# Projections in fp32r parts, paced loads, contiguous FFN chunks and a second layer whose scores are made two times

## The chip, the cores and the metric

The kernel runs on the 8 cores of one Trainium2 chip, two dies of four cores. Each core computes one of 8 batch rows (128 tokens of 512 features) with its own copy of all weights, and no core talks to another. The metric is device time in microseconds of the slowest core.

## What is computed

```python
x = x + _L0_xattn_ref(_layernorm(x, axis=-1), ctx_4096, ctx_4096, mask_1x1xSxS2_bk0, ...)   # 32 query heads, 8 key heads of 128
x = x + _L0_ffn_ref(_layernorm(x, axis=-1), gate_t, up_t, down_t, gate_s, up_s, down_s)      # 512 -> 1792 -> 512, integer weights
x = x + _L1_xattn_ref(_layernorm(x, axis=-1), ctx_4096, mask_Bx1x4096_ff1, ...)              # 8 heads of 8, four patches of 128
x = x + _L1_ffn_ref(_layernorm(x, axis=-1), W, bias, A, Bf, coeffs, scales)                  # 512 -> 512, W plus a rank-256 update
```

The first attention is `softmax(30*tanh(q k / 30 / sqrt(128)))` with rotary positions on q and k and a mask, and it reads 20 weight tiles of 1,048,576 bytes. The FFN is `down(silu(gate(x)) * up(x))`. The second attention works on the transposed picture: its patches are the four 128-wide column parts of a row, its heads have 8 channels, its output passes a gelu.

## The kernel before

Everything is written out by hand: each engine has its own instruction list, and semaphores order them. SP issues most loads, POOL issues the FFN weights.

**Weights of the first attention.** `TILES` lists 20 tiles (q, k, v, o; 128 x 2048 floats each). They go through a ring of `RING` = 3 slots; SP's `tile(n)` waits until tile n-3 is released. A q, k or v tile is split: ACT's `first_part` copies it to fp32r (`split_hi`, two halves), DVE's `second_part` makes the rest (`split_lo`), and `project` (L756) runs 12 fp32r matmuls of 128x512 on them: hi by hi, lo by hi, hi by lo. Only k0 goes in as plain fp32, in 4 matmuls, which the records show as 8. o tiles are always plain fp32 (`output`, L811).

**Loop over the 8 key heads.** For each g, TensorE runs `queries(g+1)` (L756), `attend(g)` (L792), most of `output(g-1)` (L811), `turn` (L771), `turn_outputs` (L800), the last of `output(g-1)`, and `scores(g+1)` (L779). ACT does tanh, exp and copies, DVE the rotary products, masks and normalising. POOL issues the FFN loads in steps (`LOADS_OF_STEP`), and ACT sums the squares of each FFN chunk (L370).

**Flag.** The FFN has a quick fp32r way and an exact way for large integers. DVE tests the largest sum of squares once all 12 chunks have been squared, TensorE spreads the flag, and every core takes the quick way here. So the norm ahead of the FFN comes after the last chunk has landed and been squared. `keep_warm` (L740) issues transposes whose results nobody reads; 30 of them stand here.

**FFN.** Four chunks of 512, 512, 512 and 256 columns: gate and up (L901), scaling on DVE, silu on ACT, a transpose (L917), fp32r parts, and `contract` (L886) of chunk c-2. At its end x is updated and normalised again.

**Second layer.** `merge` (L949) builds the last FFN's weight from its rank-256 update. `queries1` and `keys1` (L959, L960) are fp32. Their results are stacked three times over 32 rows in fp32r, so `head_scores` (L972) runs one pass of 32-row matmuls, four for each head. DVE takes the largest of each row (L673), ACT makes the exp in four pieces for each head (L461), TensorE transposes the weights (L983), DVE copies them (L683), and `head_outputs` (L990) adds up all heads. Then come a division, gelu, `wo1` (L1015), the fourth norm, four transposes, a split into fp32r and 12 matmuls (L1027), and the result (L720), which SP stores.

Of the kernel before, what the change touches and what calls it, by code (L numbers as in the profile page):

```python
# [3 lines left out]

# [29 lines left out]
WHOLE = 2048.0  # L34
# [4 lines left out]
HG, GROUPS = 4, 2  # L39
NO_KEY = 1e9 * 8 ** 0.5  # L40
# [5 lines left out]
TILES = [("q", 0), ("k", 0), ("v", 0), ("q", 1), ("q", 2), ("k", 1), ("o", 0), ("q", 3), ("v", 1), ("o", 1)]  # L46
# [4 lines left out]
RING = 3  # L51

SPLIT = [t for t in TILES if t[0] in "qv" or t == ("k", 1)]
M = {t: n for n, t in enumerate(SPLIT)}

ROPES = [("q", 0), ("k", 0), ("q", 1), ("q", 2), ("k", 1)] + [("q", g) for g in range(3, NKV)]
# [3 lines left out]
def build(nc, io, out):  # L60
    with ExitStack() as ctx:
# [4 lines left out]
        x = sb("x", [P, D])  # L66
        ident, ones = sb("ident", [P, P]), sb("ones", [P, P])
        minus_half = sb("minus_half", [P, 1])
        cos, sin = sb("cos", [P, DH]), sb("sin", [P, DH])
        cos_q, sin_q = sb("cos_q", [P, DH]), sb("sin_q", [P, DH])  # L70
        mask_t, mask_q = sb("mask_t", [P, S], U8), sb("mask_q", [P, S], U8)
        allowed, empty, seen_q, keep = sb("allowed", [P, S]), sb("empty", [P, S]), sb("seen_q", [P, S]), sb("keep", [P, 1])
        stats, mv, rstd = sb("stats", [P, 6]), sb("mv", [P, 2]), sb("rstd", [P, 1])
        xn = sb("xn", [P, D])
        xnT_s = [sb(f"xnT_{n}", [P, KT, S], F32R) for n in ("hi", "lo")]
        ctxT = sb("ctxT", [P, KT, S])
        ctxT_s = [sb(f"ctxT_{n}", [P, KT, S], F32R) for n in ("hi", "lo")]
        ring = sb("ring", [P, RING, KT * W])
        split = [sb(f"split_{n}", [P, 2, KT * W], F32R) for n in ("hi", "lo")]
# [4 lines left out]
        prob = sb("prob", [P, 2, G, S])  # L84
        o_inv, o_sb = sb("o_inv", [P, 2, G // 2]), sb("o_sb", [P, 2, G // 2, DH])
        oT = sb("oT", [P, 2, G, S])
        gate, up, down = sb("gate", [P, KT * FF], F32R), sb("up", [P, KT * FF], F32R), sb("down", [P, FFT, D], F32R)
        hT = [part[:, 0, 0:2 * W].rearrange("p (c t s) -> p c t s", c=2, s=S) for part in split]
        squares, sums = sb("squares", [P, KT * W], BF16), sb("sums", [P, 3 * len(CHUNKS)])
        large_any, large = sb("large_any", [P, 1]), sb("large", [P, 1])  # L90
        flag = sb("flag", [1, 1], I32)
        down_s = sb("down_s", [P, D])
        warm = sb("warm", [P, 1])
        ctx1, wqk1, wv1 = sb("ctx1", [P, D]), sb("wqk1", [P, 2 * GROUPS, P]), sb("wv1", [P, E1])
        qk_const, bv1 = sb("qk_const", [P, 8]), sb("bv1", [P, E1])
        v1 = sb("v1", [P, NP, H1, DH1])
        key_mask, seen = sb("key_mask", [P, D]), sb("seen", [P, D])
        sums1, sums1_inv = sb("sums1", [P, H1 * NP]), sb("sums1_inv", [P, H1 * NP])
        top1, shift1, o1_inv = sb("top1", [P, 2, NP]), sb("shift1", [P, 2, NP]), sb("o1_inv", [P, NP, H1, DH1])
        wo1, bo1 = sb("wo1", [E1, P]), sb("bo1", [P, 1])  # L100
# [5 lines left out]
        EXTRAS = {"gate_s": len(TILES) - 3, "up_s": len(TILES) - 2, "w1": len(TILES) - 1}  # L106
        gate_s, up_s = slot(EXTRAS["gate_s"])[:, 0:FF], slot(EXTRAS["up_s"])[:, 0:FF]
        w1 = slot(EXTRAS["w1"]).rearrange("p (k n) -> p k n", k=KT)
        lora_a, lora_b = oT[:].rearrange("p t h s -> p t (h s)"), v_aug[:].rearrange("p g c -> p (g c)")[:, 0:RT * D].rearrange("p (t n) -> p t n", t=RT)

        flat = lambda t: t.rearrange("p h s -> p (h s)")
        gated, silu = [flat(qT[:, n]) for n in range(2)], [flat(prob[:, n]) for n in range(2)]
        upped, hidden, ffn_out = flat(rope_a[:]), flat(rope_b[:]), flat(turned[:])

        q1, k1 = [flat(kT[:, n * G:(n + 1) * G]) for n in range(GROUPS)], [flat(ctxT[:]), flat(rope_b[:])]
        q1_hi, k1_hi = flat(xnT_s[0][:]), flat(xnT_s[1][:])
        q1_stack, k1_stack = [[flat(t[:, n]) for n in range(GROUPS)] for t in hT]

        WIDE = H1 * (E1 + DH1)
# [3 lines left out]
        y1, result = flat(rope_a[:]), flat(turned[:])  # L123

        w1_hi, w1_lo = down[:, 0:KT, :], down[:, KT:2 * KT, :]
        gelu1 = ctx1[0:E1, :]
        inv1, o1 = flat(kT[0:E1, 0:G]), flat(kT[0:E1, G:2 * G])

        exact = [flat(kT[:, n * G:(n + 1) * G]) for n in range(2)]
# [968 lines left out]
```

## Time and profile before

| | us |
|---|---|
| median of 3 runs, slowest core | 196.62 (196.62 to 199.13) |
| profiled execution, span of the slowest core (core 3) | 201.8 |
| spans of the 8 cores in it | 193.4 to 201.8 |
| busy on core 3: PE, DVE, ACT, POOL | 187.2, 100.2, 94.2, 27.5 |

### The profile page before, as it was taken

Reading aid. Unit: us, or ns where it says so; the run is one execution under the profiler, and the core shown is the slowest. Engines: PE = TensorE matmul, PEld = TensorE weight load, DVE = VectorE, ACT = ScalarE, POOL = GpSimd, SP = SyncE. Lnnn points to the kernel's source line nnn. Section 1 sums busy time; section 2 is a strip of 40 time slices with the busy share of each in tenths; the row PEclk is TensorE's granted clock in tenths of the full one; section 3 lists DMA queues with packets and bytes.
Section 4 is the critical chain, followed back from the end, with each engine's and each line's share of the span. In section 5 each row is a group of like instructions: output and inputs, shape, how many; then the busy total and the mean of one; then the engine's idle time right before and its main releaser. Section 6 shows DMA issues by size and latency. Waiting matters only on the chain.

```text
span 201.8 us, 2264 instructions; the slowest of 8 cores (193.4 to 201.8 us)
## 1 busy us (share of the span) xinstructions
PE 187.2 (93%) x800; PEld 132.7 (66%) x800; DVE 100.2 (50%) x171; ACT 94.2 (47%) x177; POOL 27.5 (14%) x44
## 2 busy tenths in 40 slices
PE   6768989899799999999999989999999979999993
PEld 6643867685484675757585547988885448777392
DVE  1192682792490643927171114255436577266671
ACT  2323174701991835659582874122150468268220
POOL 2100000212213030121304001007051000000040
PEclk9996788888888888888888888888888885589999
DMA  6899677299699999999999987950000000000001
GB/s 117 251 312 337 219 247 229 80 308 383 185 313 308 287 352 334 334 326 352 294 299 365 327 247 201 365 182 3 0 0 0 0 3 0 3 0 3 0 0 52
DMA packets 7869, 38.46 MB, mean 191 GB/s; under 512 B 1776, under 2 KB 2096, under 8 KB 4016
## 3 DMA queue, kind: packets, MB, share of 16 engines
q1 hardware_dynamic: 6128, 27.27, 40.3%
q0 software_dynamic: 1728, 11.01, 18.7%
q8 instruction: 8, 0.13, 0.3%
q14 instruction: 5, 0.04, 0.1%
HBM read 38.02 MB, written 0.26 MB: 190 GB/s over the span
## 4 chain that ended last, share of the span: by engine, by line
PE 82%; DMA 11%; DVE 2%; SPq 2%; ACT 1%; issue 1%; DVEq 0%
PE bank L811 17%; PE bank L756 15%; PE pair L740 6%; DMA ring<-in_wk 6%; DMA ring<-in_wo 5%; PE bank L990 5%; PE bank L779 4%; PE pair L901 4%; PE bank L901 4%; PE bank L886 4%; PE pair L792 3%; PE bank L983 3%; PE bank L949 3%; PE bank L800 2%; PE bank L771 2%; PE bank L1027 1%
## 5 line engine op out<-in xcount | busy, mean ns | idle before, releaser
L504 DVE TENSOR_TENSOR split_lo<-ring,split_hi 128x1024 fp32r<-128x1024 f32 x22 | 26.1, 1225 | 24.4 <-ACT split_hi L379 24.4
L811 PE MATMUL bank<-ring,oT 128*128 128x512 f32 x64 | 36.2, 702 | 0.5 <-DMA ring<-in_wo 0.5
L379 ACT ACTIVATE split_hi<-ring 128x1024 fp32r<-128x1024 f32 x22 | 22.0, 1048 | 15.7 <-DMA ring<-in_wq 9.9
L740 PE MATMUL pair<-ident 128*128 128x128 f32 x142 | 20.6, 308 | 1.7 <-POOL ident L259 1.7
L740 PEld LDWEIGHTS pair<-ident 128*128 128x128 f32 x142 | 19.2, 160 | 4.3 <-issue 2.5
L811 PEld LDWEIGHTS bank<-ring,oT 128*128 128x128 f32 x64 | 13.1, 222 | 12.6 <-issue 11.8
L274 POOL TENSOR_TENSOR turned<-rope_a,rope_b 128x512 f32<-128x512 f32 x7 | 8.9, 1266 | 56.6 <-DVE rope_b L530 52.6
L338 ACT ACTIVATE qT<-bank 128x512 f32<-128x512 f32 x8 | 4.8, 595 | 25.2 <-PE bank L771 25.2
L756 PE MATMUL bank<-split_hi,xnT_hi 128*128 128x512 f32 x32 | 12.7, 524 | 1.7 <-DVE xnT_lo L508 1.7
L779 PE MATMUL bank<-qT,kT 128*128 128x512 f32 x16 | 10.1, 721 | 1.7 <-ACT qT L338 1.0
L756 PEld LDWEIGHTS bank<-split_hi,xnT_hi 128*128 128x128 f32 x32 | 6.9, 217 | 6.4 <-issue 3.6
L792 PEld LDWEIGHTS pair<-v_aug,prob 128*128 128x128 f32 x64 | 9.9, 222 | 1.2 <-issue 0.6
L543 DVE TENSOR_TENSOR prob<-prob,allowed 128x512 f32<-128x512 f32 x8 | 5.5, 692 | 10.0 <-ACT prob L351 10.0
L990 PE MATMUL bank<-qT,ring 128*64 128x128 f32 x64 | 10.5, 316 | 0.0
L792 PE MATMUL pair<-v_aug,prob 128*128 128x129 f32 x64 | 9.9, 307 | 0.0
L756 PE MATMUL bank<-split_hi,xnT_lo 128*128 128x512 f32 x32 | 9.6, 428 | 0.0
L756 PE MATMUL bank<-split_lo,xnT_hi 128*128 128x512 f32 x32 | 9.6, 428 | 0.0
L265 POOL TENSOR_SCALAR rstd<-mv 128x1 f32<-128x1 f32 x4 | 0.9, 228 | 61.4 <-DVE mv L494 61.4
L683 DVE COPY qT<-bank 128x512 f32<-128x512 f32 x8 | 5.5, 690 | 7.3 <-PE bank L983 7.2
L528 DVE TENSOR_TENSOR rope_a<-bank,cos_q 128x512 f32<-128x512 f32 x8 | 5.5, 689 | 7.3 <-PE bank L756 7.3
L771 PEld LDWEIGHTS bank<-ident,turned 128*128 128x128 f32 x40 | 5.6, 157 | 5.3 <-issue 4.0
L990 PEld LDWEIGHTS bank<-qT,ring 128*64 128x64 f32 x64 | 8.2, 158 | 1.2 <-issue 0.9
(163 smaller groups left out, 330.6 us busy)
## 6 DMA issues: line engine op xcount, KB each, us to landing
ring<-in_wq SPq DMA_DIRECT2D x8, 1024.0 KB, 9.2
ring<-in_wo SPq DMA_DIRECT2D x8, 1024.0 KB, 10.6
gate<-in_gate POOLq DMA_DIRECT2D x3, 1024.0 KB, 10.6
up<-in_up POOLq DMA_DIRECT2D x3, 1024.0 KB, 11.0
down<-in_down POOLq DMA_DIRECT2D x3, 1024.0 KB, 10.7
ring<-in_wk SPq DMA_DIRECT2D x2, 1024.0 KB, 8.4
ring<-in_wv SPq DMA_DIRECT2D x2, 1024.0 KB, 11.3
ring<-in_w SPq DMA_DIRECT2D x1, 1024.0 KB, 6.8
```

Source lines behind the costliest of these rows:

```text
L274: nc.gpsimd.tensor_tensor(turned[:], rope_a[:], rope_b[:], ALU.add).then_inc(rope_add, 1)
L379: nc.scalar.activation(split[0][:, m % 2, half], ring[:, n % RING, half], ACT.Copy).then_inc(split_hi, 1)
L504: nc.vector.tensor_tensor(split[1][:, m % 2, half], ring[:, n % RING, half], split[0][:, m % 2, half].bitcast(F32), ALU.subtract).then_inc ...
L740: nc.tensor.transpose(bank[4][:, 0:P], ident[:], ident[:])
L756: last = nc.tensor.matmul(dst, stationary[:, k, :], moving[:, k, :], start=(n == 0 and k == 0), stop=(n == len(passes) - 1 and k == KT - 1))
L771: last = nc.tensor.transpose(t_ps[:, h * S:(h + 1) * S], turned[:, h, :], ident[:])
L779: nc.tensor.matmul(s_ps, kT[:, g, :], qT[:, g % 2].rearrange("p h s -> p (h s)"), start=True, stop=True).then_inc(s_mm, 1)
L792: last = nc.tensor.matmul(o_ps[:, b, j * OA:(j + 1) * OA], prob[:, g % 2, h, :], v_aug[:, g, :], start=True, stop=True)
L811: last = nc.tensor.matmul(y_ps, oT[:, g % 2, h, :], w[:, h, :], start=(g == 0 and h == 0), stop=(g == NKV - 1 and h == G - 1))
L886: mm = nc.tensor.matmul(dst[:, 0:w], part.bitcast(F32) if general else part, weight, start=(first and m == 0), stop=(last and m == 1))
L901: last = nc.tensor.matmul(dst[:, 0:w], xnT_s[m][:, k, :], part_of(name, c)[:, k * w:(k + 1) * w], start=(m == 0 and k == 0), stop=(m == 1 ...
L990: last = nc.tensor.matmul(o1_ps[0:E1, p * P:(p + 1) * P], v1_wide[p][:, E1 * u:E1 * (u + 1)], pT1[u % 2][:, p, :], start=False, stop=(u == ...
```

## The change

- **Order and form of the first projections.** k0 comes first, in four contiguous pieces with a semaphore each; q0 and v0 in two. All three go in as plain fp32 (`WHOLE`), without the split. The norm's transposes and q0's turn sit between their halves. The norm before q is reduced to subtracting the mean; 1/std goes into the rotary tables.
- **Paced loads.** `DEEP` = 6 slots while the memory of the `down` weights is free (`deep` lies under it); SP and POOL then wait for tiles to free it. FFN chunks are issued one for each step, three in the last, three behind the norm. x is loaded by ACT's queue, the rotary tables and masks in one DMA. `gate`, `up` and `down` chunks are each one contiguous block of DRAM. `up_s` becomes a 128x14 table, applied per partition behind the hidden transpose; the 896 KB broadcast of it goes away.
- **Squares behind the activations.** Five chunks are squared in the attention loop, six among the FFN's activations, and the last is tested by magnitude on DVE. The FFN always runs the quick way; the flag is read behind it, and the exact way would run in addition. DVE, ACT and TensorE now read the flag and branch.
- **Norms in column parts.** The norm ahead of the FFN subtracts the mean in two column halves, and 1/std enters at the gate's and up's scaling. x enters the residual by a matmul with the identity. `contract` writes two column sides, the first finished earlier, and each is scaled, added and measured by itself. The last norm's mean and 1/std come behind the last products, through column sums of the weight (`column_sums`).
- **Second layer.** q and k stay plain fp32 (9 of 32 rows used). `scores1` runs over heads inside a patch, so neighbours in the queue use different 32-row strips; DVE takes row maxima; `scores2` computes the scores transposed, subtracts the maxima by a second set of 16 matmuls, and ACT's exp of a whole head writes what the outputs need. There is no transpose of weights. `group_outputs` writes four 32-column strips. `keep_warm` is gone from this layer. The whole of it is emitted inside a branch of TensorE.

```diff
-TILES = [("q", 0), ("k", 0), ("v", 0), ("q", 1), ("q", 2), ("k", 1), ("o", 0), ("q", 3), ("v", 1), ("o", 1)]
+TILES = [("k", 0), ("q", 0), ("v", 0), ("q", 1), ("q", 2), ("k", 1), ("o", 0), ("q", 3), ("v", 1), ("o", 1)]
...
+DEEP = 2 * RING
+WHOLE_RING = 3 * DEEP
+
+WHOLE = [("k", 0), ("q", 0), ("v", 0)]
+PARTS = [4, 2, 2]
+SPLIT = [t for t in TILES if t[0] in "qkv" and t not in WHOLE]
 M = {t: n for n, t in enumerate(SPLIT)}
 
...
+        LOADS = [("gate", 0), ("up", 0), ("gate", 1), ("up", 1), ("gate", 2), ("up", 2), ("down", 0), ("gate", 3), ("up", 3), ("down", 1), ("down", 3), ("down", 2)]
+        LOADS_OF_STEP = [0, 1, 1, 1, 1, 1, 1, 3]
+        CHECKS_OF_STEP = [0, 0, 1, 1, 1, 1, 1, 0]
+        CHECKS_OF_CHUNK = [[[5], [6], []], [[], [], [7]], [[], [8], [10, 9]], [[], [], []]]
...
+            return io[name][P * KT * c0:P * KT * (c0 + w)].rearrange("(p n) -> p n", p=P)
...
+                if n >= DEEP:
+                    released(n - DEEP if n < WHOLE_RING + RING else n - RING)
...
             sp.dma_start(ctxT[:], io["ctx_t"]).then_inc(ctx_in, 16)
-            for n in range(1, RING):
+            parts(0)
+            sp.dma_start(early[:, D:], io["tables"]).then_inc(tables_in, 16)
...
+                if TILES[n] == ("o", NKV - 3):
+                    sp.wait_ge(tile_used, AT["v", 1] + 1)
+                    sp.dma_start(cs[:], io["lora_cs"]).then_inc(cs_in, 16)
+                    for t in range(RT):
+                        sp.dma_start(lora_b[t], io["lora_b"][t]).then_inc(lora_b_in, 16)
+                    for t in range(RT):
+                        sp.dma_start(lora_a[t], io["lora_a"][t]).then_inc(lora_a_in, 16)
...
+            sp.wait_ge(tile_used, len(TILES))
+            sp.wait_ge(w_in["up"][LAST_CHUNK], 16)
+            sp.dma_start(w1, io["w1"]).then_inc(w1_in, 16)
+            sp.wait_ge(w_in["down"][2], 16)
+            sp.dma_start(down_s[:], spread(io["down_s"], D)).then_inc(down_s_in, 16)
...
+                    if name == "down" and c < DEEP - RING:
+
+                        pool.wait_ge(tile_used, WHOLE_RING - RING + c + 1)
...
+                feed_forward_weights(LOADS_OF_STEP[g] if g < NKV - 1 else 0)
...
+                    pool.wait_ge(tile_used, AT["o", NKV - 3] + 1)
+                    feed_forward_weights(LOADS_OF_STEP[g])
             rstd_of(1)
+            feed_forward_weights(len(LOADS) - loaded[0])
...
+                for t in range(w // P):
+                    f = c0 // P + t
+                    nc.scalar.activation(hT[0][:, c % 2, t, :], ht_ps[c % 2][:, t * S:(t + 1) * S], ACT.Copy, scale=up_s[:, f:f + 1]).then_inc(ffn.h_hi, 1)
...
+            def activations(ffn):
+                for c in range(len(CHUNKS)):
+                    early, mid, behind = CHECKS_OF_CHUNK[c] if not ffn.general else ([], [], [])
+                    for n in early:
+                        sum_squares(n)
+                    silu_of(ffn, c)
+                    for n in mid:
+                        sum_squares(n)
+                    if c:
+                        hidden_hi(ffn, c - 1)
+                    if c < len(CHUNKS) - 1:
+                        for n in behind:
+                            sum_squares(n)
+                hidden_hi(ffn, len(CHUNKS) - 1)
+                for n in behind:
+                    sum_squares(n)
+
+            activations(fast)
...
+                nc.scalar.activation(pT1[u], sc_ps[u].rearrange("p (a i) -> p a i", a=NP), ACT.Exp, scale=DH1 ** -0.5).then_inc(p1_out, 1)
...
+                    for side in SIDES:
+                        nc.vector.tensor_scalar(xn[:, side], rows[:, side], mv[:, 0:1], None, ALU.subtract).then_inc(ln_xn, 1)
...
+                nc.vector.tensor_reduce(sums[:, len(LOADS) - 1 + n:len(LOADS) + n], src, AX.X, ALU.max, apply_absolute_value=True).then_inc(largest, 1)
...
+            for n, side in enumerate(SIDES):
+                dve.wait_ge(fast.y2_mm, n + 1)
+                nc.vector.tensor_tensor(ffn_out[:, side], y2_ps[n], down_s[:, side], ALU.mult).then_inc(y2_scaled, 1)
+                dve.wait_ge(y2_scaled, n + 1)
+                dve.wait_ge(x_done, 1)
+                nc.vector.tensor_tensor(x[:, side], x[:, side], ffn_out[:, side], ALU.add).then_inc(x_done, 1)
+                dve.wait_ge(x_done, n + 2)
+                nc.vector.bn_stats(stats[:, n, :], x[:, side]).then_inc(ln_stat, 1)
...
+                nc.vector.tensor_reduce(tops[g][:, 32 * h:32 * h + NP], sc_ps[u].rearrange("p (a j) -> p a j", a=NP), AX.X, ALU.max).then_inc(top_done, 1)
...
+            nc.vector.scalar_tensor_tensor(result, z_ps, rstd[:], xn[:], ALU.mult, ALU.add).then_inc(z_done, 1)
...
             keep_warm(20)
-            pe.wait_ge(x_lo, 1)
+            pe.wait_ge(ctx_in, 16)
+            project("k", 0, kv_ps, between=lambda: transpose_rows(s_ps))
+            pe.wait_ge(x_full, 1)
...
+            project("v", 0, kv_ps, between=lambda: turn(R["q", 0]))
...
+            merge(0)
+            transpose_halves()
+            keep_warm(2)
...
+                    contract_side(LAST - 1, 0, range(KT))
+                    contract_side(LAST - 1, 1, range(KT // 2))
+                    contract_side(LAST, 0, range(KT // 2)).then_inc(ffn.y2_mm, 1)
+                    contract_side(LAST - 1, 1, range(KT // 2, KT))
+                    contract_side(LAST, 1, range(KT // 2)).then_inc(ffn.y2_mm, 1)
...
+                def scores1(g):
+
+                    pe.wait_ge(q1_out, g + 1)
+                    pe.wait_ge(k1_full, g + 1)
+                    if g:
+                        pe.wait_ge(merge_out, 2)
+                    for p in range(NP):
+                        cut = slice(p * P, (p + 1) * P)
+                        for h in range(HG):
+                            rows = slice(32 * h, 32 * (h + 1))
+                            mm = nc.tensor.matmul(sc_ps[HG * g + h][:, cut], q1[g][rows, cut], k1[g][rows, cut], start=True, stop=True)
+                            if p == NP - 1:
+                                mm.then_inc(s1_mm, 1)
...
+                def scores2(g):
+
+                    pe.wait_ge(tops_out, g + 1)
+                    pe.wait_ge(row_set, NP)
+                    for shifting in range(2):
+                        for p in range(NP):
+                            cut = slice(p * P, (p + 1) * P)
+                            for h in range(HG):
+                                rows = slice(32 * h, 32 * (h + 1))
+                                stationary, moving = (minus_row[p][rows, :], tops_rows[g][rows, :]) if shifting else (k1[g][rows, cut], q1[g][rows, cut])
+                                mm = nc.tensor.matmul(sc_ps[HG * g + h][:, cut], stationary, moving, start=(not shifting and p == 0), stop=(shifting == 1 and p == NP - 1))
+                                if shifting and p == NP - 1:
+                                    mm.then_inc(s2_mm, 1)
...
+                    for p in range(NP):
+                        for h in range(HG):
+                            last = nc.tensor.matmul(o1_ps[COLS * h:COLS * (h + 1), p * P:(p + 1) * P], v1_cols[:, p, HG * g + h, :], pT1[HG * g + h][:, p, :],
+                                                    start=(g == 0 and p == 0), stop=(g == GROUPS - 1 and p == NP - 1))
...
+                queries1(1)
+                scores1(1)
+                turn_tops(0)
+                scores2(0)
+                turn_tops(1)
+                scores2(1)
+                group_outputs(0)
+                merge(3)
+                group_outputs(1)
...
+                for k in range(KT):
+                    last = nc.tensor.matmul(y1T_ps[:, k * S:(k + 1) * S], gelu1[:, k * P:(k + 1) * P], wo1[:], start=False, stop=(k == KT - 1))
+                last.then_inc(y1T_mm, 1)
+                nc.tensor.matmul(y1_ps, wo1[:], gelu1, start=False, stop=True).then_inc(y1_mm, 1)
```

## Rows read from the trace of the kernel before

**Rows 1.** The cores view: span and mean granted TensorE clock of two cores.
```profile
core 3: 201.8 us, clock 0.827
core 4: 197.8 us, clock 0.928
```

**Rows 2.** Chain of work that ended last, core 3 (start us, us, what).
```profile
15.98 5.77 PE bank L756 x8
...
27.46 6.32 PE bank L756 x24
...
78.11 1.05 PE bank L811 x2
79.17 1.05 PE bank L779 x2
80.22 3.15 PE bank L756 x12
83.37 1.06 PE pair L792 x8
84.43 3.15 PE bank L811 x6
87.59 0.52 PE bank L771 x4
88.11 0.52 PE bank L800 x4
...
117.74 5.26 PE bank L811 x10
...
128.72 2.10 PE bank L901 x8
...
152.67 4.20 PE bank L949 x8
...
198.69 0.69 DVE turned L720
```

**Rows 3.** Windows of core 3: engines' busy us (instructions), granted clock, DMA share, GB/s.
```profile
0.00:38.00 38.00, 30.45 (x133) 22.80 (x134) 19.84 (x35) 14.50 (x18) 3.04 (x13) 0.86 0.75 227
38.00:120.00 82.00, 79.50 (x289) 52.31 (x288) 38.21 (x60) 49.02 (x65) 14.10 (x17) 0.81 0.96 312
```

**Rows 4.** DMA view of core 3: total; then the load of x, KB, us to landing.
```profile
DMA packets 7869, 38.46 MB, mean 191 GB/s; under 512 B 1776, under 2 KB 2096, under 8 KB 4016
...
x<-in_x SPq DMA_DIRECT2D x1, 256.0 KB, 3.0
```

**Rows 5.** Chain of work that ended last, core 4: last load, FFN, first scores.
```profile
103.48 16.41 DMA down<-in_down
...
119.91 1.16 ACT squares L370 x2
...
127.24 2.37 PE bank L901 x8
...
157.57 0.27 PE bank L972 x2
...
158.17 0.00 PE pair L972
```

**Rows 6.** The same chain of core 4, later: second layer's heads at two clocks.
```profile
166.95 1.04 PE pair L972 x4
...
171.98 1.90 PE bank L990 x8
...
177.08 1.02 PE bank L990 x8
```

**Rows 7.** Timeline of core 3, second layer (start, us, engine line op, idle before).
```profile
156.15 0.55 DVE L497 TENSOR_SCALAR xn<-x,mv,rstd 128x512 f32<-128x512 f32 x1 [0.42 <-POOL rstd L267]
...
163.89 0.69 DVE L673 TENSOR_REDUCE top<-bank 128x4 f32<-128x512 f32 x1 [1.24 <-PE pair L972]
...
183.79 1.28 ACT L476 ACT_TABLE_LOAD   x1
...
194.91 0.60 ACT L486 ACTIVATE xnT_hi<-bank 128x512 fp32r<-128x512 f32 x1 [1.29 <-PE bank L734]
```

More of the change, by code:

```diff
@@ L3 @@
 from contextlib import ExitStack
+from dataclasses import dataclass
 import concourse.bass as bass
@@ L170, in build @@
+        AHEAD = [[1, 2], [3, 4]] + [[m] for m in range(5, len(SPLIT))]
         AHEAD += [[]] * (NKV - len(AHEAD))
@@ L858, in _ @@
                     turn(R["q", g + 1])
+                if g == NKV - 1:
+                    output(g - 1, range(G - 2, G - 1))
                 turn_outputs(g)
@@ new lines, in _, with products @@
+            merge(0)
+            transpose_halves()
+            keep_warm(2)
+            def products(ffn, dst, rows, n, first, last):
+                name, c, k, w = PIECES[n]
+                pe.wait_ge(piece_in[n % 2], 16 * (n // 2 + 1))
+                weight = exact[n % 2][:, 0:w]
+                for t, side in zip(dst, [slice(0, w)] if len(dst) == 1 else SIDES):
+                    for m, part in enumerate(rows):
+                        mm = nc.tensor.matmul(t[:, 0:side.stop - side.start], part.bitcast(F32), weight[:, side], start=(first and m == 0), stop=(last and m == 1))
+                mm.then_inc(USED[n][0], 1)
@@ new lines, in into @@
+            def into(ffn, name, c, dst):
+                n = PIECES.index((name, c, 0, CHUNKS[c][1]))
+                if ffn.general:
+                    for k in range(KT):
+                        products(ffn, [dst], [part[:, k, :] for part in xnT_s], n + k, k == 0, k == KT - 1)
+                else:
+                    pe.wait_ge(w_in[name][c], 16)
+                    w = CHUNKS[c][1]
+                    for m, ready in enumerate((x_out, x_lo)):
+                        for k in range(KT):
+                            if k % (KT // 2) == 0 and (name, c) == ("gate", 0):
+                                pe.wait_ge(ready, 2 + k // (KT // 2))
+                            last = nc.tensor.matmul(dst[:, 0:w], xnT_s[m][:, k, :], part_of(name, c)[:, k * w:(k + 1) * w], start=(m == 0 and k == 0), stop=(m == 1 and k == KT - 1))
+                    last.then_inc(ffn.gate_mm if name == "gate" else ffn.up_mm, 1)
@@ L938, in _ @@
-            with pe.If(large_integers > 0):
-                feed_forward(general=True)
-            with pe.Else():
-                feed_forward(general=False)
-            def merge(k):
-                pe.wait_ge(extra_in[3], 16)
-                pe.wait_ge(lora_set, RT)
-                for t in range(RT):
-                    last = nc.tensor.matmul(merge_ps[k], lora_a[:, t, k * P:(k + 1) * P], lora_b[:, t, :], start=(t == 0), stop=(t == RT - 1))
-                last.then_inc(merge_mm, 1)
@@ L1021, in _ @@
-            keep_warm(8)
-            pe.wait_ge(x_out, 3)
-            products = [(xnT_s[0], w1_hi, w_hi_done), (xnT_s[1], w1_hi, x_lo), (xnT_s[0], w1_lo, w_lo_done)]
-            for n, (rows, weight, ready) in enumerate(products):
-                for k in range(KT):
-                    pe.wait_ge(ready, 3 if ready is x_lo else k + 1)
-                    last = nc.tensor.matmul(bank[5], rows[:, k, :], weight[:, k, :], start=(n == 0 and k == 0), stop=(n == len(products) - 1 and k == KT - 1))
```

925 lines of the change are left out of this document (495 added, 430 removed).

## The prediction

> **What bounds the kernel now.** I read the cores first. Core 3 is the slowest and had a mean granted clock of 0.827, core 4 is 4.0 us shorter at 0.928 [rows 1]. They are bound by different things, so I followed the chain that ended last on both.
>
> On core 3 it is TensorE. One round of the key-head loop stands in the chain as 1.05, 1.05, 3.15, 1.06, 3.15, 0.52 and 0.52 us without a gap: last output, scores, queries, attend, outputs and the two turns, 10.5 us in all [rows 2]. In the window from 38 to 120 us PE is busy 79.5 of 82 us at clock 0.81 [rows 3]. Ahead of it, PE is busy 30.45 of 38 us, and the DMA moves 227 GB/s against 312 later [rows 3]: the early loads do not use what the engines can give. Cut into stages, core 3 reads so [rows 2]:
>
> - start to the first queries of the loop: the 24 matmuls at 27.46 are v0's 12 and the 12 of queries(1), so the loop begins at 27.46 + 3.15 = 30.6
> - loop, to 117.74 + 5.26 = 123.0: 92.4 us
> - norm, flag and idle transposes to the first gate matmul at 128.72: 5.7 us
> - FFN to 152.67: 24.0 us
> - second layer to the result at 198.69 + 0.69 = 199.4: 46.7 us
> - store and end: 2.4 us. Sum 201.8.
>
> On core 4 the chain is held by loads. The last FFN chunk takes from 103.48 to 119.89 to come, its squares are on the path at 119.91, and the FFN begins at 127.24 [rows 5]. There TensorE has been done with the loop before the flag can be made.
>
> In the second layer both cores run part of the time at the lower level of 1.2 GHz: four fp32 output matmuls (8 records) take 1.90 us at 171.98 and 1.02 us at 177.08 [rows 6].
>
> **The change, part by part, on core 3.**
>
> *First projections and loads.* k0, q0 and v0 lose the split, so nothing of ACT and DVE stands between landing and use; in exchange q0 and v0 become plain fp32, 4 matmuls for 12 parts. k0's four took 5.77 us while its load was still coming [rows 2]; in the loop one such matmul (2 records) takes 1.05, so four cost 4.2 us against 3.15 split: +1.05 us each for q0 and v0, ahead of the loop and under the loads. What sets the loop's start is then the load of q1, the tile behind x, ctx, k0, tables, q0 and v0: 4.9 MB. At 312 GB/s [rows 3] that is 15.7 us, plus some 2.3 us for issue and first landing (a 256 KB load lands in 3.0 us [rows 4], 0.8 of which is its transfer), plus 1 us for the first half of its split: 19.0. Bounds: 15.7 + 1 without any latency, and at the early rate of 227 GB/s [rows 3] 21.6 + 3.3 = 24.9. I take 19.0, since six slots let SP issue seven tiles without a wait, where three held it back. Gain 11.6 us.
>
> *Loop.* TensorE's work there: eight times attend, outputs and turn of outputs, 1.06 + 4.20 + 0.52; seven times queries, scores and turn, 3.15 + 1.05 + 0.52; k1 and v1, 3.15 each and k1's turn 0.52 [rows 2]: 46.2 + 33.0 + 6.8 = 86.1 us. Before, the loop took 92.4, so 6.3 were stalls and the second layer's values, which leave it. With deeper prefetch I leave 2.5 us of stalls: 88.6. Bounds: 86.1 and 92.4. ACT loses seven of its twelve chunk squares here, so nothing queues behind them; the five that stay sit at the end of a step as before. Do the loads keep up? Up to the last o tile they are 20 tiles, six FFN chunks, rank factors and small ones, 29 MB, at 312 GB/s 93 us plus 2.3: 95, against 107.6 for the loop's end. They do on this core.
>
> *Norm and flag.* The flag no longer stands ahead. Left are stats and mean on DVE, half a subtraction, two transposes, a half copy, while merge(0) fills TensorE (2.1 us, half of the 4.20 for four products in merge(0) and merge(1) before [rows 2]). I take 3.0 instead of 5.7; bounds 2.1 (merge alone) and 5.7.
>
> *FFN.* The same columns in fp32r; contract's matmuls become twice as many of half the width, which costs nothing as long as a weight load hides below 256 columns. DVE loses one of four operations per chunk. ACT gets six squares; they lie behind silu, in the time TensorE needs for gate and up of the next chunk (4.2 us). Their danger is the load: down1 and down3 are issued only when the loop ends, and ACT waits for them ahead of silu(3). 34 MB have to be in by then, 111 us; it is needed at about 107.6 + 3 + 12 = 122. Covered here. Cost 24.0, unchanged; bounds 23 and 27.
>
> *Second layer.* From the last FFN matmul, at full clock: scaling, sum, statistics of the second side at half width, then mean and 1/std: xn is ready after 3.6 us (before: 156.15 + 0.55 - 152.67 = 4.0 [rows 2, 7]). Two v adds, one merge sum and keys1(0) on DVE 2.2, keys1(1) 0.9, scores1(0) 0.9: 7.6. Then DVE bounds: a key product 0.7 and eight row maxima at 0.69 [rows 7]: 13.8. Turn and copy of the maxima 0.55, scores2(1) 1.9: 16.2. Four whole-head exps at 0.6, the time of a 512-wide ACT copy [rows 7]: 18.7. Table load 1.28 [rows 7] with its dummy, copy of the outputs 0.6: 20.8. Transposes, division, gelu, transposes, mask: 2.9. y1 twice and a column sum 2.1, 12 fp32r products 2.6, result 0.8: 29.2. That rests on the 32-row and 32-column matmuls overlapping fourfold. The row that bears on it: 16 one-pass matmuls of four heads took 0.61 us from 157.57 to 158.18 [rows 5], while four of one head took 1.04 at half clock [rows 6], 0.52 at full; four times that would be 2.1. So they overlap 3.4-fold. No row shows fp32 doing it, nor column strips. With all of TensorE's work behind xn at 1.2 GHz, 11 us more: 40. The layer has long waits for DVE and no idle transposes now, and before it fell to 1.2 GHz in this layer even with them, then rose again [rows 6]. I take 34, between the two.
>
> The Trainium skill (TensorEngine Tiling (Array Packing), PSUM Bottleneck) warns that packing speeds up TensorE but not the reading of PSUM, which then can become the bound. This trace agrees as far as it goes: the row maxima are the longest run in my walk. The skill (TensorE: Matmul & The Clock Gate, Part 3) gives a measured 3.07-fold gain for four 32-row tiles of 512 columns; by that, the 128 packed matmuls here would be an estimated 10.6 us of TensorE instead of 8.2, and the total 2 us longer at most.
>
> *Sum.* 19.0 + 88.6 + 3.0 + 24.0 + 34.0 + 2.4 = 171.0 us, against 201.8 for the profiled execution. The median of the runs is 196.62, 0.974 of that span; 171.0 x 0.974 = 166.6, so 167.
>
> **A check on core 4's kind.** Where the clock is full, the loads decide. All but the last 0.9 MB must be in before down2 is tested: 38.46 - 0.92 (the up scale) - 0.9 = 36.6 MB [rows 4], 117 us at 312 GB/s plus 2.3. Then the test, chunk 3 and the last contraction, some 6 us, the layer and the end: 119.6 + 6 + 34 + 2.4 = 162, by 0.974 158. So this kind of core is next in line, 9 us behind.
>
> **Rivals.**
>
> *Full clock on all cores.* Then 158. For it: core 4 ran at 0.928 [rows 1]. Against it: TensorE will be denser, and the slower cores were dense. Chance 0.17.
>
> *The early loads do not get denser.* Eight cores load at once, and 227 GB/s may be contention, not issue. The loop then begins at 24.9: 171.0 + 5.9 = 176.9, by 0.974 172. Chance 0.13. For it: several narrow early DMAs share the engines. Against it: 312 came with the same tiles and eight cores.
>
> *New waits.* Squares hold silu(3) or the flag's read and branch stand ahead of the last scaling (FFN 27), and the second layer stays at 1.2 GHz (40): 171.0 + 9 = 180, by 0.974 175. Chance 0.15.
>
> *Packing fails: slower.* The second layer has 32 + 64 + 32 = 128 small fp32 matmuls; if they run one behind the other at 0.255 us (1.02 for four [rows 6]), they take 32.6 us instead of 8.2, and at half clock, 0.475 each, 60.8 instead of 15.2. That adds 24.4 or 45.6: 195.4 or 216.6, by 0.974 190 or 211. It decides from about 35 us more, that is 0.35 us for each. For it: no row for fp32 or column strips. Against it: the 3.4-fold overlap in rows 5, and a dense TensorE tends to the full clock. Chance 0.06.
>
> **How the numbers follow.** The forecast has 0.49, at 160 to 173. Full clock, thin loads and new waits add 0.45, from 156 to 180. The range 156 to 180 leaves out packing and the ends, some 0.15. This kernel's runs can tell about 2% from no change. Slower by over 2% (above 200.6) needs the packing to fail at half clock: 0.03. Within 2% (192.7 to 200.6): a failure in part, 0.03. Faster: 0.94.
>
> **What would show it.** In the profile after: queries(1) at about 19 us with over 300 GB/s in the first 38; the loop's end near 108 on a core at clock 0.81; the first gate matmul 3 us behind it and no squares in front; FFN 24 us; from its last matmul to the result 34 us, with scores1 as 16 matmuls in about 1 us (full clock). Wrong would be: waits for down chunks on ACT or DVE in the FFN, TensorE running one small matmul after the other, or a loop in which TensorE waits for the ring.

## The result, and the profile after

| | before | after | forecast |
|---|---|---|---|
| median of 6 runs | 198.11 us (196.62 to 199.13) | 160.86 us (159.89 to 180.08) | 167.0, range 156 to 180 |
| ratio, 95% interval | | 0.8114, 0.806 to 0.8168 | 0.85 |
| profiled execution | 201.8 | 162.5 | 171.0 |

The change makes the kernel 19% faster. The ratio rests on the four executions of 159.89 to 160.88 us; of the other two, one took 180.08, with a granted clock of 0.832 on two neighbouring cores (4 and 5) that took 178.2 and 178.1 us beside 156 to 158 on the six others, and one is the profiled execution, 164.27, in which core 2 is 3.7 us above the next core.

The cores view after. Core 2 is the slowest, and I set it beside core 5, whose TensorE waits for no load in the FFN.

```profile
core 2: 162.5 us, clock 0.978
core 5: 156.9 us, clock 1.000
```

The windows view of core 2 (engines' busy us, granted clock, DMA share, GB/s).

```profile
0.00:38.00 38.00, 32.94 (x129) 21.18 (x130) 22.54 (x43) 15.94 (x21) 3.12 (x12) 1.00 0.93 302
38.00:100.00 62.00, 61.50 (x258) 39.06 (x256) 34.11 (x51) 36.47 (x51) 17.43 (x21) 1.00 1.01 314
100.00:120.00 20.00, 16.03 (x66) 12.77 (x65) 6.02 (x12) 10.37 (x22) 6.34 (x13) 0.83 0.83 265
```

Against [rows 3]: the early loads move 302 GB/s where 227 did, and TensorE is busy 61.5 of 62 us, now at clock 1.00 for 0.81. The DMA share of 1.01 beside it says that both are full.

The chain of core 2: q0's load and projection, the first queries of the loop, one loop round, the late scales, the FFN's end, then the second layer.

```profile
3.53 8.42 DMA ring<-in_first
...
12.08 3.67 PE bank L908 x8
...
22.07 2.78 PE bank L908 x12
...
60.26 0.86 PE bank L961 x2
61.12 0.86 PE bank L931 x2
61.98 2.74 PE bank L908 x12
64.73 0.89 PE pair L944 x8
65.62 2.58 PE bank L961 x6
68.20 0.44 PE bank L923 x4
68.64 0.44 PE bank L952 x4
...
75.93 33.47 DMA up_s<-in_up_s
...
109.49 0.76 DVE qT L737
...
129.24 0.84 PE pair L1125 x8
...
136.39 0.31 PE bank L1149 x2
...
137.50 1.07 PE bank L1132 x2
...
139.33 1.17 PE bank L1149 x32
...
143.84 2.07 PE bank L1168 x64
...
148.83 1.01 PE pair L1178 x32
...
159.28 0.75 DVE turned L856
```

One round is 8.8 us, for 10.5 in [rows 2]: the same work at full clock. The FFN is the one stage that grew: its first scaling starts at 109.49, after `up_s`, a load of 7 KB that took 33 us to come. The timeline of core 2 shows that TensorE had begun 9 us before, stood still for 3.72 us once two chunks were ahead, and was slow behind that wait:

```profile
100.51 1.17 PE L1045 MATMUL bank<-gate,xnT_hi 128*128 128x512 f32 x4 [0.25 <-ACT xnT_hi L507]
...
111.81 1.11 PE L1063 MATMUL bank<-ident,rope_b 128*128 128x128 f32 x4 [3.72 <-DVE rope_b L745]
112.58 2.06 PE L1045 MATMUL bank<-gate,xnT_hi 128*128 128x512 f32 x4
```

Such a group of four takes 1.08 us further on in the same core's FFN, and the granted clock between 111.8 and 118.0 us is 0.51. So the late scales cost core 2 twice: 3.7 us of waiting and an estimated 3 us at the lower level, together the 6.7 us by which its FFN is longer than core 5's.

The DMA view (KB each, us to landing) of core 2: the scales are the slowest loads of all.

```profile
gate_s<-in_gate_s SPq DMA_DIRECT2D x1, 896.0 KB, 32.4
...
up_s<-in_up_s SPq DMA_DIRECT2D x1, 7.0 KB, 33.5
```

On seven cores the end of the FFN came 4 to 7 us earlier, at 122.3 to 125.3. The chain of core 3 goes through the last down chunk and a small load that SP issues behind it:

```profile
100.82 16.73 DMA down<-in_down
...
118.89 6.38 DMA bv<-in_bv
125.31 1.10 PE pair L1125 x8
```

That of core 5 has no load in this stretch:

```profile
101.67 2.08 PE bank L1045 x8
...
123.65 0.84 PE pair L1125 x8
```

Stage by stage, by the same cuts as the forecast:

| stage, us | before, core 3 | forecast | after, core 2 | after, core 5 |
|---|---|---|---|---|
| start to queries(1) | 30.6 | 19.0 | 22.1 | |
| loop | 92.4 | 88.6 | 75.9 | |
| norm and flag | 5.7 | 3.0 | 2.5 | 101.7 in all up to here |
| FFN | 24.0 | 24.0 | 28.7 | 22.0 |
| second layer | 46.7 | 34.0 | 30.8 | |
| store and end | 2.4 | 2.4 | 2.5 | |
| sum | 201.8 | 171.0 | 162.5 | 156.9 |

### The profile page after: what moved, and what is told of

Same layout as the page of the kernel before. It is cut to its first block, busy times and chain, and to the rows that moved or that the text cites. A ratio compares the mean times of both kernels' runs of the same rounds, so it can differ in the third digit from the quotient of the medians.

```text
span 162.5 us, 2326 instructions; the slowest of 8 cores (155.5 to 162.5 us)
## 1 busy us (share of the span) xinstructions
PE 148.0 (91%) x856; PEld 100.5 (62%) x856; DVE 89.2 (55%) x162; ACT 81.5 (50%) x127; POOL 31.9 (20%) x52
## 4 chain that ended last, share of the span: by engine, by line
PE 56%; DMA 26%; DVE 8%; SPq 5%; issue 2%; ACT 1%; DVEq 0%
DMA up_s<-in_up_s 21%; PE bank L908 16%; PE bank L961 8%; DMA ring<-in_first 5%; PE bank L931 3%; PE bank L1168 2%; PE pair L944 2%; SPq L297 2%; PE bank L1015 2%; PE bank L1045 2%; PE bank L923 2%; PE bank L1082 2%; PE pair L1045 2%; PE bank L952 1%; DVE sums L724 1%
## 5 line engine op out<-in xcount | busy, mean ns | idle before, releaser
L961 PE MATMUL bank<-deep,oT 128*128 128x512 f32 x32 | 15.0, 593 | 0.0
L961 PE MATMUL bank<-ring,oT 128*128 128x512 f32 x32 | 15.0, 595 | 0.0
L610 DVE TENSOR_TENSOR split_lo<-deep,split_hi 128x1024 fp32r<-128x1024 f32 x10 | 12.3, 1269 | 4.1 <-ACT split_hi L467 4.1
L610 DVE TENSOR_TENSOR split_lo<-ring,split_hi 128x1024 fp32r<-128x1024 f32 x8 | 11.5, 1476 | 0.0
L467 ACT ACTIVATE split_hi<-deep 128x1024 fp32r<-128x1024 f32 x10 | 10.0, 1046 | 0.4 <-DMA deep<-in_wq 0.4
L908 PE MATMUL bank<-ring,ctxT 128*128 128x512 f32 x16 | 7.9, 604 | 1.3 <-DMA ring<-in_first 1.3
L467 ACT ACTIVATE split_hi<-ring 128x1024 fp32r<-128x1024 f32 x8 | 8.0, 1048 | 1.5 <-DMA ring<-in_wq 1.5
L961 PEld LDWEIGHTS bank<-ring,oT 128*128 128x128 f32 x32 | 5.6, 190 | 5.1 <-issue 4.4
L436 ACT ACTIVATE prob<-bank 128x512 f32<-128x512 f32 x8 | 4.7, 593 | 7.3 <-PE bank L931 7.3
L961 PEld LDWEIGHTS bank<-deep,oT 128*128 128x128 f32 x32 | 5.5, 190 | 3.9 <-issue 3.8
```

The lines of the kernel that those rows point to most:

```text
L467: nc.scalar.activation(split[0][:, m % 2, HALVES[i]], tile_at(n)[:, HALVES[i]], ACT.Copy).then_inc(split_hi, 1)
L610: nc.vector.tensor_tensor(split[1][:, m % 2, half], tile_at(n)[:, half], split[0][:, m % 2, half].bitcast(F32), ALU.subtract).then_inc(spl ...
L908: last = nc.tensor.matmul(dst, stationary[:, k, :], moving[:, k, :], start=(n == 0 and k == 0), stop=(n == len(passes) - 1 and k == KT - 1))
L961: last = nc.tensor.matmul(y_ps, oT[:, g % 2, h, :], w[:, h, :], start=False, stop=(g == NKV - 1 and h == G - 1))
```

## The experiments

### The packed loops of the second layer, taken out of turn

The loops of `scores1`, `scores2` and the group outputs are turned round, so that neighbouring matmuls use the same strip of the array. The 128 matmuls are the same.

```diff
-                    for p in range(NP):
-                        for h in range(HG):
+                    for h in range(HG):
+                        for p in range(NP):
```

> The changed kernel with the loops of the three packed products of the second layer turned: all four patches of a head, then the next head, so neighbours in the queue use the same 32-row or 32-column strip. The same 128 fp32 matmuls. Theory that neighbours in different strips overlap: the 16 matmuls of one scores step grow from 1.17 us to about 4 x 4 x 0.22 = 3.5, the 32 of the second scores from 2.1 to 7, the outputs from 1.0 to 3.5; with the second group's share of it on the path about 10 to 17 us more, 171 to 178. The first head's maxima can begin earlier, which gives back up to 2. Rival: TensorE reorders or overlaps regardless of the order in the queue (the kernel before overlapped heads issued one after the other); then 161.

Measured: 184.5 us (183.98 to 185.06), ratio to before 0.9257 (0.9192 to 0.9322): 23.6 us more than the change as made, or 22.6 by the two ratios to before, as this was another chip. That is also more than the 10 to 17 us expected, which counted no loss of clock. Its chain on core 6, and windows of the same core:

```profile
133.09 1.30 PE bank L1149 x13
...
135.83 1.07 PE bank L1132 x2
...
137.67 4.29 PE bank L1149 x32
...
152.72 9.21 PE bank L1168 x64
...
168.15 2.39 PE pair L1178 x32
```

```profile
133.00:137.60 4.60, 3.89 (x35) 2.92 (x34) 3.24 (x5) 0.89 (x2) 0.17 (x1) 1.00 0.02 4
137.60:142.00 4.40, 4.33 (x33) 4.11 (x33) 2.08 (x4) 0.01 (x1) 0.00 (x0) 0.62 0.00 0
...
152.70:162.00 9.30, 9.28 (x65) 9.06 (x66) 1.77 (x3) 1.82 (x4) 0.00 (x0) 0.50 0.01 2
```

Two effects have to be kept apart. At clock 1.00 the 16 matmuls of `scores1(0)` take 2.74 us (133.09 to 135.83), packed 1.11 (136.39 to 137.50 on core 2 after), and the last 16 of the outputs 2.39 against 1.01: packing is worth 2.4 to 2.5-fold.

The 3.7 to 4.5-fold of the other rows (4.29 to 1.17, 9.21 to 2.07) holds a clock of 0.50 to 0.62 as well. It fell in a stretch in which TensorE was busy 4.33 of 4.40 us, and between 150 and 160 us it was 0.50 on all eight cores. A wait of 0.8 us stands ahead of that stretch here, and one of the same length stands there in the packed kernel, which kept 1.00.

So packing of fp32, by rows and by columns, is shown to work; undone, it costs more than the 15.9 us that the whole second layer gained. The forecast's rival priced a failure at 24.4 us or more. That 23.6 comes near it is chance: 24.4 stands for 0.255 us a matmul at full clock throughout, where the runs show 0.17 (2.74 for 16) at 1.00 and 0.29 (9.21 for 32) at 0.50.

The Trainium skill (TensorE: Matmul & The Clock Gate, Part 3) gives 3.07-fold for four 32-row tiles of 512 columns. With fp32 matmuls of 128 columns the runs here show less, 2.5-fold, where the clock is equal.

### The ring with three slots

`DEEP` is set to `RING`, so SP runs three tiles ahead instead of six. The memory `deep` under the `down` weights goes with it, so the down chunks wait for no tile.

```diff
-DEEP = 2 * RING
+DEEP = RING
```

> The changed kernel with three ring slots instead of six; all else as it is, down chunks wait for no tile. Theory that the deep ring keeps the loads dense: the loop's queries and outputs wait for their tiles, the early 38 us fall from about 300 to 230 to 260 GB/s, and the loop ends 5 to 12 us later: 166 to 173. Rival: paced FFN loads and the contiguous first tiles alone do it, and the last loads still land in time: 161 to 163.

Measured: 176.58 us (175.34 to 178.81), 15.7 more than after (199.0 for before on this chip, so 0.887 of it for 0.811), and more than the 166 to 173 expected. Core 4, windows, then its chain:

```profile
0.00:38.00 38.00, 32.48 (x127) 21.09 (x128) 21.64 (x41) 14.38 (x20) 3.11 (x12) 1.00 0.77 242
38.00:100.00 62.00, 55.08 (x222) 35.34 (x220) 30.85 (x45) 33.14 (x45) 14.36 (x15) 0.94 0.91 295
```

```profile
20.99 8.08 DMA ring<-in_wk
...
42.74 13.03 DMA ring<-in_wq
```

On the eight cores the early rate is 242 to 264 GB/s, for 299 to 306 with six slots, and the later one 293 to 314, for 309 to 334. So the thin early loads of before were due to how far ahead SP could issue, not to eight cores loading at once: that rival is refuted. The forecast counted this as a gain at the start only; here the loss goes on through the loop, where TensorE waits for its tiles (busy 55.08 of 62 us, and at 0.94).

### Strided chunks, and loads in a bunch

First, the FFN chunks are laid out in DRAM as before, so that the rows of a chunk lie apart and not one behind the other; second, `LOADS_OF_STEP` asks for the chunks in bunches.

```diff
-            return io[name][P * KT * c0:P * KT * (c0 + w)].rearrange("(p n) -> p n", p=P)
+            return whole[:, KT * c0:KT * (c0 + w)]
```

> The changed kernel with the FFN weights laid out in DRAM as before, so that a chunk's 128 rows of 8 KB lie 28 KB apart instead of one behind the other. Theory: the pieces are 8 KB both ways, the rate stays 310 to 330 GB/s and the time 160 to 161.5. Rival: a contiguous megabyte is read faster; then the windows from 38 to 100 us show 3 to 8 per cent fewer GB/s, down2 lands later, and the time is 162 to 165.

```diff
-        LOADS_OF_STEP = [0, 1, 1, 1, 1, 1, 1, 3]
+        LOADS_OF_STEP = [0, 2, 2, 2, 0, 0, 0, 3]
```

> The changed kernel with the six FFN chunks of the loop issued two each in steps 1 to 3 instead of one each in steps 1 to 6; the last six stay. Theory that pacing matters: three megabytes come ahead of ring tiles between 28 and 55 us, 3 us for each, and TensorE waits for q or o tiles there; the loop ends 2 to 6 us later: 163 to 167. Rival: six slots hold enough tiles in advance, so the order among loads does not matter as long as the total does: 160 to 161.5.

Measured: 160.42 and 161.37 us, ratios 0.8066 (0.7904 to 0.8227) and 0.8185 (0.8002 to 0.8369), with 315 to 329 and 322 to 327 GB/s between 38 and 100 us on the eight cores. Neither differs from the change as made within these intervals of 2%: contiguous chunks and the pace of their loads carry nothing that could be measured, and the theory of 163 to 167 us for the bunched loads missed.

### Before, with the gap filled; before, without the down test

24 transposes are put into the kernel before, where TensorE waits at the start of the second layer's heads.

```diff
+            for _ in range(24):
+                nc.tensor.transpose(bank[1][:, 0:P], ident[:], ident[:])
```

> The kernel before with 24 transposes that nobody reads between the first four heads' scores of the second layer and the first turn of weights, where TensorE stands idle for 1.3 to 2.8 us while DVE and ACT work on the first head. Theory: the fall to 1.2 GHz that every core shows behind this gap for some 12 us comes from the idle time; filled, the clock stays at 2.4 GHz, four output matmuls take 1.0 us throughout instead of 1.9, and the layer becomes bound by ACT's 2.7 us for each head: 4 to 6 us faster than before, 192 to 194. Rival: the clock falls because of the work in that stage, 32-row matmuls and transposes, with or without a gap; then 197 to 199.

Measured: 194.19 us (192.14 to 201.27), before on the same chip 198.09. Windows of core 2, and one head of its chain:

```profile
155.00:165.00 10.00, 10.00 (x86) 8.05 (x84) 8.35 (x18) 8.00 (x41) 0.00 (x0) 1.00 0.01 2
165.00:180.00 15.00, 15.00 (x89) 9.84 (x87) 9.79 (x19) 9.11 (x33) 0.00 (x0) 1.00 0.01 2
```

```profile
164.22 1.02 PE bank L990 x8
```

The head that took 1.90 us in [rows 6] takes 1.02. The 1.2 GHz stretch of before was caused by the gap ahead of it; useless work in the gap removes it. It cost 3 to 4 us: 3.9 by the medians, 3.0 by the median span of the cores above clock 0.9 (188.4 for 191.4).

In the other run the down chunks are left out of the large-integer test of before, so it no longer waits for the last load.

```diff
-            checks = LOADS
+            checks = LOADS[0:8]
```

> The kernel before without the four down chunks in the test for large integers: this part of the test is left out. Theory that on a core at full clock the norm waits for the last chunk's landing and square: the FFN begins where TensorE ends the loop, and 2 to 4 us go: 194 to 196.5. Rival: the contraction then waits for the same chunk, or the loop's end itself is set by the loads, and nothing is gained: 197 to 199. Either way it bounds what taking the flag off the path can give by itself.

Measured: 194.21 us (189.79 to 197.28) against 198.09, and 186.6 for 191.4 by the median span of the cores above clock 0.9. The test's place ahead of the FFN cost 4 to 5 us: the first gate matmul comes at 116.2 to 121.9 on the eight cores, where the profile of before has 122.6 to 128.7 (127.24 in [rows 5]).

### The late scales

The wait on `up_s` is the one new wait in the profile after. First both scales are moved ahead, `gate_s` before the last two output tiles; then the small loads of the second layer too.

```diff
             sp.dma_start(early[:, D:], io["tables"]).then_inc(tables_in, 16)
+            sp.dma_start(up_s[:], io["up_s"]).then_inc(up_s_in, 16)
...
+                    sp.wait_ge(tile_used, AT["q", NKV - 2] + 1)
+                    sp.dma_start(gate_s[:, 0:FF], spread(io["gate_s"], FF)).then_inc(gate_s_in, 16)
```

> The changed kernel with the load of the up scales (7 KB) issued right behind the tables and the broadcast of the gate scales issued behind the rank factors, ahead of the last two o tiles. Theory: six of eight cores wait 2.2 to 8.3 us for the up scales at the first gate scaling, because this tiny load is the last in a queue that six slots keep full; TensorE runs up to two chunks ahead, so a wait above some 4 us moves the FFN's end. Then the wait goes to 0, the slowest core loses 1 to 4 us: 157 to 159 us against 160.9. Rival: the FFN is held anyway by the last down chunk and its test, and the layer behind it by the small loads issued after that chunk; then the wait vanishes and the time stays at 160 to 161.

> As before this one, and the five small loads of the second layer (context, value weights, their bias, query and key weights, output weights; 0.6 MB) are issued ahead of the wait for the loop's end instead of behind the last down chunk. Theory: on a core whose TensorE is done early (core 3 reached the second layer through a load of the value bias that landed at 125.3 us) this wait is the last one; with both gone the second layer starts at the FFN's end and the time is 155 to 157. Rival: the last down chunk and its test on DVE (landing near 117.6, then 2.3 us of maxima ahead of the last hidden part) set the end; then it is within 1 us of the kernel with the scales alone.

Measured: 164.3 us, ratio 0.8238 (0.8169 to 0.8308), and 164.49, ratio 0.8217 (0.8124 to 0.8309). No core waits for scales, and neither kernel is faster; both are above what even the rival of the first expected, 160 to 161. The chain of core 1 in the first of them says why:

```profile
77.34 20.62 DMA ring<-in_wo
```

0.9 MB were put ahead of the last output tile; it came later, and the FFN began at 101.5 to 104.6 instead of 100.1 to 101.7. The wait moved from behind the loop into it. (Part of this shift can be the chip: on a third one the unchanged kernel began its FFN at 100.4 to 102.8.)

So next only the 7 KB of `up_s` move, and beside that run two edits of the test of the down chunk's magnitudes, and the change as made once more, all on one chip.

> The changed kernel once more, unaltered, beside the three edits of it. Every theory: 160 to 161.5 us, as measured (160.86).

> Only the scales of the up projection (7 KB) are loaded early, behind the tables; those of the gate stay where they are. In the changed kernel's profile up_s lands 1.5 us (core 0) to 2.2 us (core 2) after gate_s, and the first gate scaling waits for both. Theory (the scales' landing sets the start of the FFN's VectorE work): that wait shrinks by 1.5 to 2.2 us on the cores that wait 3 to 8 us, the time is 159 to 160.9. Rival (the last down chunk's landing sets the end on most cores): no change within 0.5 us, 160.3 to 161.3.

```diff
-                if c == LAST and not ffn.general:
-                    magnitude(1)
-                    squared_magnitudes()
...
-            magnitude(0)
             hidden_rows(fast, LAST)
```

> The magnitude test of the second layer's down projection, two sums on VectorE of 1.12 and 1.14 us, is left out with its flag (so large integers are not treated in that layer; everything else is computed). Theory (the VectorE work between the last scaling and the last matmul of the down projection lies on the path that sets the end): 1.5 to 2.5 us less, 158.4 to 159.4. Rival (it lies beside the wait for the last down chunk): no change, 160.3 to 161.3.

```diff
-                    flag_of_all()
                     contract_side(LAST - 1, 0, range(KT))
...
                     contract_side(LAST, 1, range(KT // 2)).then_inc(ffn.y2_mm, 1)
+                    flag_of_all()
```

> As the run with the early up scales, and the magnitude test is kept but taken after the last hidden part is made, its flag matmul behind the contraction. Theory: the sums leave the path and nothing takes their place, 158 to 160. Rival (the flag's round trip, 2.3 us of sums and 0.5 to 1 us of matmul and copy, then holds up the scaling of the down projection's output): 160.3 to 162.

This chip was slower for both kernels: before 203.85 us, and the change as made 165.47 where 160 to 161.5 was expected. Eight of ten executions of the two kernels with early up scales had a pair of cores or more at 0.82 to 0.84, and none of the eight of the other two; no run shows whether the edit has a part in that. So I compare the spans of the cores above clock 0.9, over all executions of each kernel:

| | median of all runs | median span of those cores | cores |
|---|---|---|---|
| change as made | 165.47 | 158.8 | 32 |
| up scales early | 181.31 | 159.4 | 24 |
| no magnitude test | 164.29 | 159.1 | 32 |
| test behind, up scales early | 185.02 | 162.1 | 36 |

None is faster; the rivals, which expected no gain, came nearer each time, and the third edit cost more than its rival said.

*Up scales early.* In the change as made all eight cores had waited 1.9 to 9.0 us for `up_s`; now three wait 4.1 to 6.9 us, for `gate_s`. On its slowest core the chain has the down chunk in the scales' place, and no less late:

```profile
104.47 16.91 DMA down<-in_down
```

*No test.* The 2.26 us of VectorE sums leave the chain, and on five cores TensorE is through with the FFN in 21.8 to 21.9 us (100.73 to 122.57 us on core 1), where the change as made has 22.0 to 24.1 on the cores whose scales come in time or nearly so. The whole gains nothing from it, for three reasons. Where no load is late the sums cost next to nothing: core 5 above has 22.0 with them, and TensorE is full beside them there.

```profile
112.00:118.00 6.00, 6.00 (x48) 5.71 (x48) 4.71 (x11) 5.19 (x10) 1.29 (x1) 1.00 0.65 183
118.00:124.00 6.00, 5.93 (x51) 5.65 (x49) 4.56 (x15) 4.03 (x12) 0.00 (x0) 1.00 0.50 147
```

Where the FFN does end earlier, on cores 2, 5 and 7, TensorE then waits 1.5 to 2.8 us for `bv`, the small load that SP issues behind the last down chunk, and the clock between 126 and 132 us is 0.72 to 0.74. Core 5 of this run, chain:

```profile
119.96 6.22 DMA bv<-in_bv
...
126.23 1.50 PE pair L1120 x8
```

And the slowest cores, 0 and 3, are those whose scales come last: 18.6 and 19.2 us from the first scaling to the FFN's end, where the five such cores with the test have 18.5 to 19.8. The sums, `bv` and the scales thus stand in for one another. No run takes all three away, so what that would give stays open.

*Test behind.* The sums and the flag now stand behind all hidden parts. Core 5, timeline, then chain:

```profile
124.73 0.38 PE L1089 MATMUL bank<-large,ones 128*128 128x1 f32 x2 [1.04 <-DVE large L775]
126.04 1.96 PE L1124 MATMUL pair<-wv,ctx 128*128 128x64 f32 x8 [0.92 <-DVE flag L777]
```

```profile
128.00 5.86 PE bank L1014 x8
```

TensorE reads the flag before it goes on. It waits 1.0 us for `large` and 0.9 us for the flag, and then runs in 1.96 and 5.86 us what takes 0.84 and 3.49 on core 5 after. The window behind:

```profile
126.00:132.00 6.00, 5.96 (x13) 3.56 (x14) 3.99 (x11) 2.00 (x3) 1.53 (x4) 0.50 0.01 4
```

The clock behind these waits cost 3.5 us on this core. In the same window four others had a clock of 0.72 to 0.76, and three, with waits of 0.92 to 0.97 us for the flag, had 1.00; what decides between them stays open.

## Why the prediction was right, and where it was wrong

**The clock: the step that failed.** The sum was made for a core at 0.81, and in the usual executions after there is none: 0.978 to 1.000. The case that fits is the first rival, "Full clock on all cores. Then 158", to which I gave 0.17; its argument against, that the slower cores were dense, fell. The profile before was an execution in which one pair, cores 2 and 3, stood at 0.826 and 0.827 and the six others at 0.928 to 0.944; I took that pair's clock for the kernel's own. The loop shows it: 86.1 us of TensorE work by rounds of 10.5 is 72.2 by rounds of 8.8, and it took 75.9. Where a pair did run at 0.83 the forecast of 171 was too low, 178; no trace caught that, so where the 7 us lie stays open, as does what picks the pair. That 160.86 lies inside the range, and even inside the 160 to 173 of the main case, is therefore luck: the clock that this case rested on did not occur.

**The factor 0.974.** It set the timed executions of before against the profiled span, 196.62 to 201.8, and so took a sum for a held pair down to a usual execution. What the runs show is another relation: in all six executions after, the time is 1.8 to 1.9 us above the longest span. By that the check's 162 would have been 164 and not 158. So the rival's 158 is near the measured 160.86 in part by luck as well: its second layer was 3.2 us too long, and the factor took 4 us off.

The Trainium skill (TensorE: Matmul & The Clock Gate, Part 1) says that a peak-current limiter takes a whole die to 13/16 of the clock once three of its cores run dense matmuls. The trace agrees with it only in part. TensorE is busy 61.5 of 62 us in the loop, yet in five of six executions after no core was held; in the sixth two neighbours were, the other two of their die at 0.997 or above. Whole dies at 0.80 to 0.90 came three times, in one execution of the kernel before on the last chip and in one each of the strided chunks and the test behind. So what the rule describes comes at times, and often for two cores alone; the sum is better made for both clocks.

**Start of the loop, 19.0 for 22.1.** I named "the load of q1" as what sets it. On core 2 it had landed and ACT began to split it at 19.7, which by the sum's 1 us for the first half gives 20.7, for 19.0. What ended last was another path: the load of q0, which ends at 11.95 behind x, the context, k0 and the tables, and then TensorE's work without a gap up to 22.07, 10 us of projections, turns and scores that the sum left out. The denser loads it rested on came, 302 GB/s, and the run with three slots shows that the six slots made them. Six tiles, not seven, went out without a wait; the seventh was issued at 11.57, when k0 had been used.

**Norm, 3.0 for 2.5, and the end, 2.4 for 2.5.** Both near.

**FFN, 24.0.** TensorE's part was 22.0 at full clock. What was missed is the wait in front of it: `gate_s` and `up_s` stand last in SP's queue, behind the output tiles. I had followed the down chunks and the squares, and asked of no scale when it lands. The wait and the clock behind it make core 2 the slowest, with 28.7. But the three runs that move these loads show no gain: other bytes then come later, the last output tile or the last down chunk. That the bytes ahead of the FFN are the bound there fits these chains and is not shown beyond them. The check on core 4's kind had this: 119.6 for the last loads and 6 behind them gives 125.6; seven cores had the second layer's start at 122.3 to 125.3.

**Second layer, 34.0 for 30.8.** The walk at full clock gave 29.2, and that was the better number. I had added 4.8 for 1.2 GHz, as its idle transposes go. The clock held, at 1.00 from 129.24 to 160.00 us. Before lost 3 to 4 us behind a gap of 1.3 to 1.5 us in this layer; in the packed part TensorE of core 2 waits 0.4 to 0.8 us at a time. The packed 32 and 64 records took 1.17 and 2.07 us (0.9 and 1.9 in the walk).

**The other rivals.** Early loads that do not get denser: refuted, 302 GB/s. New waits: one came, on scales, not on squares or the flag, and made core 2's FFN 28.7 us where the rival said 27; its other half, a second layer at 1.2 GHz, did not come. Packing that fails, 190 or 211: refuted, and the first experiment shows what it would have cost.

## What to carry to other kernels

Decide for each core what holds it, and ask what clock a core has in most executions before a sum is made for the slowest one of a single profile. Small matmuls should go round the strips of the array, neighbours on different ones; in one strip they cost 2.5 times as much and then the clock as well. Once bytes and TensorE are both full, moving a late load earlier moves the wait, and what is taken off the chain by itself is replaced by the wait beside it.

## What was not expected of the hardware

- TensorE fell to 1.2 GHz while its records were without gaps, when they were 32-row matmuls in one strip after the other (9.28 of 9.30 us busy, clock 0.50).
- Two waits of 1 us for a flag were followed by a stretch at 0.50 on one core and by 1.00 on three others, and 24 idle transposes in a gap kept 1.00.
- Waits of TensorE took clock along: 3.72 us for late scales were followed by 6 us at 0.51, and 1.5 to 2.8 us for `bv` by 0.72 to 0.74, while core 3 after kept 1.00 through waits of 1.5 and 0.6 us.
- A load of 7 KB took 33.5 us when issued behind megabytes, and 256 KB (`down_s`) 4.3 us when issued after the last down chunk had landed.
- Granted clocks of 0.83 came mostly by pairs of neighbouring cores. They cost the changed kernel 20 us, but before only some 3 (200.5 us at 0.832, beside others up to 197.3).
- Rows laid out in one piece in DRAM and rows a stride apart gave the same rate, 309 to 334 and 315 to 329 GB/s on the eight cores.
